# A cross-attention kernel with its weights split on arrival, more room for turned inputs, and one list of steps for all engines

### What does this kernel compute?

```python
q = hidden_state @ Wq + bq                      # x: (8, 512, 1024), Wq: (1024, 1024)
k = encoder_hidden_state @ Wk + bk              # Wk, Wv: (1024, 256)
v = encoder_hidden_state @ Wv + bv
scores = jnp.einsum('bkgld,bksd->bkgls', q, k) * scale      # 8 groups of 4 heads, 512 x 512 each
scores = scores + encoder_attention_mask[:, :, None, :, :]
attn = jax.nn.softmax(scores, axis=-1)
out = jnp.einsum('bkgls,bksd->bkgld', attn, v)
out = out.transpose(0, 3, 1, 2, 4).reshape(b, l, H)
out = out @ Wo + bo                             # Wo: (1024, 1024)
x = out + hidden_state
mu = jnp.mean(x, axis=-1, keepdims=True)
var = jnp.var(x, axis=-1, keepdims=True)
return (x - mu) * jax.lax.rsqrt(var + EPS) * gamma + beta
```

### What does the change do?

- **Weights.** Device memory holds the weights unsplit, copied there (`relay`) from the inputs without passing through the core. A half tile lands as 256 KB in one of four places; ScalarE then writes its high part (`w_hi`) and GpSimd its low part (`w_lo`), for every half tile of every batch. The prologue and the first batch's q and kv tiles load straight from the inputs.
- **Turned inputs.** Twelve ring places are used one after the other by all inputs. The first context has a place of its own over `turned_p`, and the first raw inputs land in `probs`, `pv_sb` and `x_raw`.
- **Tail.** The last batch's output goes from `o_sb` into the ring without device memory. Each output tile of that batch is computed in two halves, `h` (features 0 to 511) during groups 5 to 7 and `e` (the rest) after group 7; VectorE adds them.
- **Order.** All engines take their steps from one sorted list of absolute places, made from durations; its batches between are 209.2 us apart (`BASE`), its first scores stand at 61.17 and 282.70 us for batches 0 and 1, and its last store at 1536.10 + 259.98 = 1796.08 us. The last score stands at 1536.10 + 196.28 = 1732.38.

```diff
-T = 25.0
...
+BASE = {1: 284.54, 2: 489.23, 3: 699.31, 4: 908.51, 5: 1117.71, 6: 1326.90, 7: 1536.10}
...
-MID = {0: "q4 q5", 1: "q6 q7", 2: "o0 o1 o2", 3: "o3 o4 o5", 4: "o6 o7", 5: "kv0 kv1 kv2", 6: "kv3 Q0", 7: "Q1 Q2 Q3"}
-TILES = {"mid": MID,
-         "first": {**MID, 0: "q1 q2 q3", 1: "q4 q5", 2: "q6 q7", 3: "", 4: ""},
-         "last": {**MID, 5: "", 6: "", 7: ""}}
...
+WINDOWS = {
+    "pro": {-1: "kv0 Q0 kv1 kv2 kv3"},
+    "first": {0: "q1 q2", 1: "q3 q4", 2: "q5 q6", 3: "q7 kv0", 4: "kv1 kv2", 5: "kv3 Q0", 6: "Q1 Q2", 7: "Q3"},
+    "mid": {0: "q4 q5", 1: "q6 q7", 2: "o0 o1 o2", 3: "o3 o4 o5", 4: "o6 o7", 5: "kv0 kv1 kv2", 6: "kv3 Q0",
+            7: "Q1 Q2 Q3"},
+    "last": {0: "q4 q5", 1: "q6 q7", 2: "o0 o1 o2", 3: "o3 o4 o5", 4: "o6 o7", 5: "h0 h1 h2", 6: "h3 h4 h5",
+             7: "h6 h7", 8: "e0 e1 e2 e3 e4 e5 e6 e7"},
+}
...
+def halves_of(what):
+    return {"h": (0,), "e": (1,)}.get(what, (0, 1))
...
+        base = BASE[t] if kind in ("mid", "last") else 0.0
+
+        def put(place, *entry):
+            entries.append((base + place, len(entries), (t,) + entry))
...
+    NW = 4
...
-        w_d = dram("w_d", [20, 2, P, KD * P], F32)
+        w_d = dram("w_d", [20, P, KD * P], F32)
...
-        w_sb = sb("w_sb", [P, 2, 2, 2, KD // 2, P], F32R)
+        with nc.sbuf_tensor("w_raw", [P, NW, 2, KD // 2, P], F32) as w_raw:
+            pass
+        w_sb = sb("w_sb", [P, NW, 2, KD // 2, P], F32R)
...
+
+        with nc.sbuf_tensor("first_c", [P, KD, 2, L], F32R) as first_c:
...
+        def direct(t, what):
...
+            return t == -1 or t == 0 and what in ("q", "kv")
...
+        def chunk_at(t, what, d):
+            if (t, what) == (-1, "C"):
+                return [first_c[:, d, i, :] for i in range(2)]
+            n = PLACE[t, what, d] % SLOTS
+            return [ring_hi[:, n, :], ring_lo[:, n, :]]
...
+        def used_up(eng, t, what, d):
...
+            n = PLACE.get((t, what, d), -1) - SLOTS
+            if n >= 0:
+                u, old, i = RING[n]
+                last = {"C": (u, "kv", 3), "X": (u + 1, "q", 7), "O": (u, "o", 7)}[old]
+                half_used(eng, last + (i // 4,))
...
+        def source(t, what):
+            return {"kv": (t, "C"), "Q": (t, "X"), "q": (t - 1, "X"), "o": (t, "O"), "h": (t, "E"), "e": (t, "E")}[what]
...
+        def first_raw(what, half):
+            return {("C", 0): probs[:, 0, :, :].rearrange("p h s -> p (h s)"),
+                    ("C", 1): probs[:, 1, :, :].rearrange("p h s -> p (h s)"),
+                    ("X", 0): pv_sb[:, :, :].rearrange("p r l -> p (r l)"),
+                    ("X", 1): x_raw[:, :, :, :].rearrange("p b l f -> p (b l f)")}[what, half]\
+                .rearrange("p (l f) -> p l f", f=128)
+
+
+        def partial(m):
+            if m < 4:
+                return x_raw[:, m // 2, 8 * (m % 2):8 * (m % 2 + 1), :].rearrange("p l f -> p (l f)")
+            return part[:, m - 4, :] if m < 6 else part_hi[:, m - 6, :].bitcast(F32)
...
+            def rows_of(i):
...
+                w, m = (wk, i) if i < 2 else (wv, i - 2) if i < 4 else (wq, i - 4)
+                return [a[:, :, m * P:(m + 1) * P] for a in w.rearrange("(r k p) c -> r p k c", r=4, p=32)]
...
+            def relay(i):
+                to = w_d[i].rearrange("p (k c) -> p k c", k=KD)
...
                     sp.dma_start(to, wo.rearrange("(k p) c -> p k c", p=P)[:, :, m * P:(m + 1) * P])\
-                      .then_inc(raw_in[i % 4], 16)
+                      .then_inc(relay_o, 16)
                     return
...
-            def keep_w(i):
-                sp.wait_ge(w_lo_done, value(i + 1))
-                for half in range(2):
-                    sp.dma_start(w_d[i, half], w_sb[:, i % 2, half, :, :, :].bitcast(F32)
-                                 .rearrange("p a k c -> p (a k c)")).then_inc(w_stored[i % 2], 16)
+                for r, rows in enumerate(rows_of(i)):
+                    sp.dma_start(to[32 * r:32 * (r + 1), :, :], rows).then_inc(relay_in, 16)
...
             def load_w(t, what, m, half):
-                c = m % 2
-                no = tile_no(t, what, m)
-
...
-                if isinstance(t, int) and t <= 1:
-                    sp.wait_ge(w_stored[c], 320)
-                sp.dma_start(w_sb[:, c, half, :, :, :].bitcast(F32).rearrange("p a k c -> p (a k c)"),
-                             w_d[W_ID[what] + m, half]).then_inc(w_in[c][half], 16)
+                n = WEIGHT[t, what, m, half]
+
+                if n >= NW:
+                    half_used(sp, halves[n - NW])
+                to = w_raw[:, n % NW, 1, :, :]
+                i = weight_id(what, m)
+                if direct(t, what):
+                    for r, rows in enumerate(rows_of(i)):
+                        sp.dma_start(to[32 * r:32 * (r + 1), :, :], rows[:, 4 * half:4 * (half + 1), :])\
+                          .then_inc(w_in[n % NW], 16)
+                    return
+                if t <= 1:
+                    if i < 12:
+                        sp.wait_ge(relay_in, 768)
+                    else:
+                        sp.wait_ge(relay_o, 128)
+                sp.dma_start(to.rearrange("p k c -> p (k c)"), w_d[i][:, 512 * half:512 * (half + 1)])\
+                  .then_inc(w_in[n % NW], 16)
...
+                if kind == "w_lo":
+                    n = WEIGHT[t, e[1], e[2], e[3]]
+                    pool.wait_ge(w_hi_done, n + 1)
+                    nc.gpsimd.tensor_tensor(w_sb[:, n % NW, 1, :, :], w_raw[:, n % NW, 1, :, :],
+                                            w_sb[:, n % NW, 0, :, :].bitcast(F32), ALU.subtract).then_inc(w_lo_done, 1)
...
+                    else:
+                        act.wait_ge(normed, group(t, d) + 1)
+                    used_up(act, *x)
+                    nc.scalar.activation(chunk_at(*x)[0], o_sb[:, :] if what == "E" else x_t[:, TURN[x] % 2, :],
+                                         ACT.Copy).then_inc(hi_done, 1)
+                elif kind == "keep" and e[1] != "e":
+                    what, m = e[1:]
+                    c = m % 2
+                    half_used(act, (t, what, m, 0 if what == "h" else 1))
+                    if what == "o":
+                        if m >= 2:
+
...
+                    elif what == "h":
+
+                        if m < 4:
+                            act.wait_ge(x_turned, 16 * NB)
+                        else:
+                            act.wait_ge(part_stored[c], STORED[t, "q", 6 + c][0])
+                        to, scale, bias = partial(m), 1.0, bo_c[:, m:m + 1]
...
+                    if t == NB - 1 and g > 0:
+                        dve.wait_ge(lo_done, CHUNK[t, "E", g - 1])
+                    else:
+                        wait(dve, out_stored, 16 * G)
                     nc.vector.tensor_tensor(o_sb[:, :], O_ps[:, :], r_all[:, :], ALU.mult).then_inc(normed, 1)
+                elif kind == "keep" and e[1] == "e":
+                    m = e[2]
+                    c = m % 2
+                    half_used(dve, (t, "e", m, 1))
+                    if m >= 2:
+
+                        dve.wait_ge(y_turned, NG * t + m - 1)
+                    nc.vector.tensor_tensor(yT_sb[:, c, :], C[c][:, :], partial(m), ALU.add).then_inc(c_free[c], 1)
...
+                if a % 12 == 0:
+                    pe.wait_ge(w_lo_done, WEIGHT[x + (half,)] + 1)
+                n_w = WEIGHT[x + (half,)] % NW
...
+                    src = source(t, what) + (d,)
```

More of the change, by code:

```diff
@@ new lines @@
+    "pro": {
[13 rows of a table added]
+        ),
+        "w_load kv": (
+            (7.2, 9),
+            (34.68, 37.45),
+            (41.17, 43.95),
+            (51.06, 55.56),
+        ),
+        "w_hi kv": (
+            (28.85, 29.91),
+            (45.23, 46.26),
+            (49.33, 50.35),
+            (55.46, 60.72),
+        ),
+        "w_lo kv": (
+            (29.5, 30.78),
+            (45.88, 47.16),
+            (49.98, 51.26),
+            (56.11, 61.37),
+        ),
+        "keep kv": (36.67, 53.06, 58.61, 66.43),
+        "hi kv": (37.27, 53.66),
+        "lo kv": (37.97, 54.36),
+        "store kv": (40.25, 59.16),
+        "mm Q": (
+            (37.39, 37.86, 38.32, 38.78, 39.25, 39.71, 40.17, 40.64, 41.1, 41.56, 42.02, 42.49),
+        ),
+        "w_load Q": (
+            (10.8, 12.6),
+        ),
+        "w_hi Q": (
+            (31.1, 31.92),
+        ),
+        "w_lo Q": (
+            (32.06, 33.34),
+        ),
+        "keep Q": (43.17,),
+        "hi Q": (43.77,),
+        "lo Q": (44.47,),
+        "store Q": (46.75,),
+        "v_turn": (None, None, 59.33, 68.47),
+        "v_store": (None, None, 61.86, 70.8),
+    },
@@ new lines, in kind_of, with places_of, tiles_in, steps @@
+def kind_of(t, batches):
+    return "pro" if t < 0 else "first" if t == 0 else "last" if t == batches - 1 else "mid"
+def places_of(t, batches):
+    return PLACES["second" if t == 1 else kind_of(t, batches)]
+def tiles_in(t, batches):
```

(173 more changed lines are left out.)

1624 lines of the change are left out of this document (992 added, 632 removed), and 249 rows, old and new, of the table PLACES.

### What did one profiled run look like?

How to read it: one execution, slowest core, us unless ns; L and a number is a source line. 1 busy time by engine, 2 the same in 40 slices (tenths; PEclk the granted TensorE clock), 3 DMA queues, 4 the chain that set the end, 5 groups by cost and what they waited for, 6 DMA issues and landing times. The chain is left out here.

```text
span 1944.9 us, 39176 instructions
## 1 busy us (share of the span) xinstructions
PE 1678.2 (86%) x14080; PEld 1140.4 (59%) x14080; DVE 1509.0 (78%) x2776; ACT 1224.5 (63%) x2877; POOL 545.5 (28%) x408
## 2 busy tenths in 40 slices
PE   4478499899989999899989999899989999998675
PEld 3255155566566666566656666566666666665254
DVE  3257688788978898788978898688978898878823
ACT  2157567666767668566767568576767668656621
POOL 2124333111532127121432127121532127200500
PEclk9679689999899999999999999999999999999678
DMA  9789887866797687967797687877797687854233
GB/s 195 190 239 258 256 224 242 241 194 191 227 292 233 183 229 255 262 198 195 226 292 234 190 229 246 260 213 200 223 297 230 194 222 263 277 163 149 93 130 108
DMA packets 314786, 425.20 MB, mean 219 GB/s; under 512 B 160736, under 2 KB 181216, under 8 KB 314592
## 3 DMA queue, kind: packets, MB, share of 16 engines
q1 hardware_dynamic: 314592, 422.69, 74.4%
HBM read 321.92 MB, written 100.66 MB: 217 GB/s over the span
## 5 line engine op out<-in xcount | busy, mean ns | idle before, releaser
L1121 PE MATMUL bank<-ring_hi,w_sb 128*128 128x512 f32 x2560 | 880.0, 409 | 80.8 <-issue 37.2
L961 ACT ACTIVATE probs<-bank,shift 128x512 f32<-128x512 f32 x1024 | 693.8, 690 | 198.8 <-DVE shift L1034 165.0
L1034 DVE CUSTOM_DVE_ANT_0 bank<-bank,mask_l 128x512 f32<-128x512 f32 x1024 | 685.1, 707 | 114.9 <-PE bank L1160 112.9
L1043 DVE STREAM_TRANSPOSE turned_p<-probs 128x2048 f32<-128x2048 f32 x256 | 586.1, 2300 | 182.9 <-PE bank L1211 133.9
L1121 PEld LDWEIGHTS bank<-ring_hi,w_sb 128*128 128x128 f32 x2560 | 493.1, 194 | 245.0 <-issue 95.3
L1121 PE MATMUL bank<-ring_lo,w_sb 128*128 128x512 f32 x1280 | 516.1, 403 | 0.4 <-issue 0.4
L1160 PE MATMUL bank<-k_stack,q_stack 96*128 96x512 f32 x1024 | 406.6, 443 | 80.0 <-ACT probs L961 55.7
L1211 PE MATMUL bank<-turned_p,v_all 32*32 32x512 f32 x8192 | 309.2, 633 | 67.4 <-DVE turned_p L1043 38.5
L847 POOL TENSOR_TENSOR ring_lo<-x_t,ring_hi 128x512 fp32r<-128x512 f32 x176 | 224.3, 1287 | 388.1 <-ACT ring_hi L906 388.1
L1160 PEld LDWEIGHTS bank<-k_stack,q_stack 96*128 96x128 f32 x1024 | 195.8, 198 | 225.8 <-ACT probs L961 117.6
L1121 PEld LDWEIGHTS bank<-ring_lo,w_sb 128*128 128x128 f32 x1280 | 249.8, 195 | 50.6 <-issue 0.8
(11 more groups left out here) (38 smaller groups left out, 752.2 us busy)
## 6 DMA issues: line engine op xcount, KB each, us to landing
w_sb<-w_d SPq DMA_DIRECT2D x296, 512.0 KB, 5.1
q_stack<-q_hi_d SPq DMA_DIRECT2D x128, 256.0 KB, 4.6
w_d<-w_sb SPq DMA_DIRECT2D x40, 512.0 KB, 4.9
x_raw<-in_ctx_dram SPq DMA_DIRECT2D x128, 128.0 KB, 4.2
x_raw<-in_x_dram SPq DMA_DIRECT2D x128, 128.0 KB, 3.8
q_hi_d<-part_hi SPq DMA_DIRECT2D x64, 256.0 KB, 5.1
q_lo_d<-part SPq DMA_DIRECT2D x64, 256.0 KB, 6.1
v_all<-v_d SPq DMA_DIRECT2D x256, 64.0 KB, 2.4
```

The lines of the kernel that those rows point to most:

```text
L961: nc.scalar.activation(probs[:, st % 2, h, :], S_ps[h][:, :], ACT.Exp, scale=-1.0, bias=shift[:, g % 2, i:i + 1], accum_out=sums[:, g % 2, ...
L1034: nc.vector.tensor_tensor_reduce(out=S_ps[h][:, :], in0=S_ps[h][:, :], in1=mask_l[:, st, :], scale=-1.0, scalar=HIGHEST, op0=ALU.add, op1= ...
L1043: nc.vector.transpose(turned_p[:, :, :, st, :].rearrange("p j h c -> p h j c"), probs[:, st % 2, :, :].rearrange("p h (j c) -> p h j c", c ...
L1121: mm = nc.tensor.matmul(C[c][:, :], w, xx[:, slot(source, d), :], start=(n == 0), stop=(n == 23))
```

### How fast was the old version?

| | busy us | share of the span |
|---|---|---|
| TensorE matmul (PE) | 1678.2 | 86% |
| VectorE (DVE) | 1509.0 | 78% |
| ScalarE (ACT) | 1224.5 | 63% |
| GpSimd (POOL) | 545.5 | 28% |
| packets of DMA queue q1 (422.69 MB), share of 16 engines | | 74.4% |

### What did the forecast say?

Between prologue and tail, TensorE with the order of its work was taken as the bound. Gains of 29 (six batches), 25 (start), 8 (first batch), 6 (last batch) and 25 (tail) make 93: 1947.6 - 93 = 1855 us, range 1810 to 1905.

### Did it help?

Run time went down by 4.6%.

The changed kernel takes 1862.55 us (median of four runs, 1858.01 to 1866.08), the kernel before 1950.39 us (four runs). The ratio is 0.9541, with a 95% interval of 0.9502 to 0.9580. The profiled execution took 1866.08 us with a span of 1864.3 us, 80.6 us under the span before (1944.9).

What follows compares the result with a forecast made beforehand.

Steps and rivals of the forecast that it cites:

- Start 25 us: Start of the kernel: first score, before at 94.3 us, planned at 61; with data later than planned, 25 us gained.
- first batch 8 us: First batch: took 231 us at a clock of 0.82, planned at 221; 8 us counted as gain.
- Six batches from 217.8 to 213 us, put at 29 us: Batches after the first, before the last: 209.2 us planned, 213 taken; 4.8 us gained in each of six, 29 us.
- Neither is the new bound: Steady batch: with 40 added splits ScalarE comes to 175 us and GpSimd to 119, both under TensorE's 202.
- I count nothing: Steady batches: weight loads halve, at a DMA share of 0.78; no gain counted for it.
- Last batch 6 us: Last batch: gets the h tiles where it had idle time; 6 us gained.
- tail 25 us: Tail, 95 us before: half of 192 projection matmuls and output store and load leave; about 65 planned, lower clock lengthens; 25 gained.
- The way to the other side: Steady batches: late loads delay splits, softmax and TensorE; 9% slip, 228 us a batch, 1970 us total; slower by over 1%: 0.06.

### Why was the prediction right, and which steps of it missed?

The forecast was 1855 us (1810 to 1905), clearly faster, and the kernel took 1862.55. The saving was put at 93 us. By the medians of the result it was 87.8, and between the two profiled executions, from which the parts below are read, 80.6. The total is nearer than its parts deserve, and that is partly luck: start, first batch and last batch came short of their terms, the batches between and the tail gave more than theirs, and in the steady batches two errors with opposite signs cancel in part.

**The cause of the gain.** The largest part that does not depend on how batches are marked is the tail, the time behind the last batch's attention: 28.0 us less (75.6 to 47.6 from the last normalisation to the end). Half of the last output projection, 96 matmuls over features 0 to 511, now runs while TensorE waited for softmax in groups 5 to 7. With these halves put back behind group 7 the tail was 66.7 us, so they are worth 19.1 us. The six batches between the first and the last give 21 to 33 us, as they are marked: five steady ones take 212.9 us each instead of 217.4 from normalisation to normalisation. The start gives 13.2 us up to the first score, and 29.4 up to the first normalisation, of which the following batch gives 8.7 back.

**Start 25 us, first batch 8 us: both missed.** The first score came 13.2 us earlier, and from there to the first score of batch 1 the kernel took 5.1 us less (237.7 to 232.6). The forecast had planned a first score at 61 us and counted on 69, as data would arrive later than planned. What held the start was not the inputs: turned ones were ready at 8.44 us, and ScalarE stood still until 29.8 us, because the rewritten list begins with a wait for four bias loads issued at 22.9 to 26.0 us. With this wait moved to the first projection output, and nothing else, the first score came at 66.9 instead of 81.1 us and the kernel took 1847.7 us. The start then gave 27.5 us, about what was forecast, and the first batch 3.7. The term of 8 had a reading error besides: it set 231 us, which is the length of a window from the first to about the last score of batch 0, against a plan of 221 from first score to next first score. By one mark these are 237.7 before and 221.5 planned, and 232.6 came. The prediction had not asked of each engine's new list what its first instruction waits for. The Trainium skill, Perfetto Trace Analysis, section Tensor Engine Instruction (MATMUL, LD_WEIGHTS), says of the execution queues that those of ScalarE, VectorE and GpSimd are "strict FIFO". The trace agrees for ScalarE: but for a table load, all its work stood behind the 27.79 us put down to the bias load.

**Six batches from 217.8 to 213 us, put at 29 us: right in the period, for partly wrong reasons.** A steady batch took 212.9 us. From batch 1 to batch 7 this made 32.7 us between first scores and 21.2 between first normalisations, on either side of the 29. Two sub-steps missed. "Neither is the new bound" was true of busy time (ScalarE came to 168 us a batch and GpSimd to 117, under TensorE's 201), but not of time: without the splits of relayed weights a steady batch took 209.3 us, as long as the 209.2 of the plan, so 40 splits on two engines with room cost 3.6 us. In that run TensorE's waits for split weights (13.4 us over five batches) were gone. And "I count nothing" for the halved loads was wrong the other way: with loads of the old 512 KB a batch took 215.1 us, so the smaller ones are worth 2.3 us. Three runs that left both alone had batches of 211.9 to 213.1 us, so each of these two numbers is uncertain by about 1 us, and the run without splits was a single one. By subtraction, the gain of 4.6 us is 2.3 from bytes, less 3.6 for the splits, and 5.9 left for the new order and the four places. That last number was not measured alone, and it takes the effects as independent.

One candidate for it is at most a part. The kernel before lost about 6 us per batch at q5, one of the projection tiles of Q, to weight loads that stood behind eight slow context loads. With those loads moved in the kernel before, TensorE's waits of this kind went from 25.6 to 2.6 us over five batches, but the batch shortened by only 1.4 us, because other waits grew. With the loads put back to that place the changed kernel stayed at 213.1 us a batch, though they held the queue only half as long there. Outside the steady batches the same move did more: the kernel before took 1920.1 us with it instead of 1949.5, a third as much as the whole rewrite saved. How much of that the rewrite contains was not measured.

**Last batch 6 us: the reason missed; tail 25 us: right, with 28.0.** The last batch was to gain because the halves fill its idle time. It gained 1.6 us between first and last score and 10.7 between first and last normalisation, and 8.7 of these 10.7 stayed when the halves were put back behind group 7. No run shows what gave them. The tail's reason, half of its matmuls and the store and load of the output gone, was right: the larger effect is the halves (19.1 us) and the smaller is the rest (8.9), in which the way through device memory was not separated. The run with the halves put back was a single one.

**The way to the other side did not come.** In it the splits hold up softmax and TensorE in turn, and a batch slips by 9% against its plan, as in the kernel before, to 228 us. The new plan slipped by 1.8% (209.2 to 212.9), and in the run without splits by nothing. Its mechanism was there in small: splits did hold up projections, but not softmax, whose waits ahead of score products were shorter with the splits (17.1 us over five batches) than without them (24.8).

**Open.** The stretch from the first normalisation to that of batch 1 grew from 229.6 to 238.3 us, and stayed there (239.6) with the bias wait moved, while between first scores it fell from 237.7 to 232.6: the first normalisation of batch 0 now comes 38.8 us behind the first score instead of 55.0, and TensorE ran 1636 matmul records in the stretch instead of 1590. It reacts to transfers (254.5 us with twice the bytes and larger copies), but how much the copying of weights inside device memory costs was not run alone.

### What carries over to other kernels?

When a kernel is rewritten into one list, go through each engine's list from its head and ask which transfer its first wait names and where that transfer stands in the queue: here a wait for four bias loads of 1 to 4 KB cost 15 us of 1862. Fill an engine that waits in the last stage with a part of the tail that needs only data already there; half of the last projection moved so was worth 19 us. Removing the longest visible wait of a steady loop can be worth little of its length, as other waits take its place: here 23 us of waits over five batches went and the batches shortened by 6.8 us together. So compare periods and not waits. And when a gain is divided by stage, choose the mark of a batch first, as first scores and first normalisations gave 32.7 and 21.2 us for the same six batches.

### What did the runs show of the hardware that was not expected?

Engines with room still charge for added work: with the splits ScalarE was busy 168 of 213 us and GpSimd 117, and the batch took 3.6 us more than in the same kernel without them.

How long loads of one size held the issuing queue differed from place to place. Eight context loads of 128 KB, in pieces of 256 bytes, held the queue for 12.2 to 13.6 us in batches 2 to 6 of the kernel before, when issued in one go ahead of q5's weights. The other eight of the same batches, in two groups of four, took 1.9 to 2.6 us a group, and in the changed kernel, with these eight put back right ahead of q5's weights, they took 6.3 to 6.5 us. What held them is not shown.

In groups 5 and 6 of the last batch TensorE was busy 32.0 of 49 us without the moved halves of the output projection, at a granted clock of 0.67, a mean of stretches at its two levels of 1.2 and 2.4 GHz. With the halves between it was busy 38.2 of 48 us at 0.89. More work thus took no more time (170.1 us for the last batch instead of 172.1), but work and clock changed together, so what the lower clock alone cost there is not shown.
